# First attention: the products for the row maxima from 32-row tiles, four heads in four row groups, issued in pairs

### What does this kernel compute?

```python
# H = 16 heads of HEAD_DIM = 8, b = 8 blocks of s = 512 tokens
qkv = (layernorm(x) @ w_qkv).reshape(b, s, 3, N_HEADS, HEAD_DIM)
q, k, v = jnp.moveaxis(qkv, 2, 0)
scores = jnp.einsum('bqhd,bkhd->bhqk', q, k) * HEAD_DIM ** -0.5
attn = softmax(scores, axis=-1)
out = jnp.einsum('bhqk,bkhd->bqhd', attn, v).reshape(b, s, d) @ w_proj + b_proj
x = x + out + ffn(layernorm(x))      # a mixture of experts, run before the attention
```

### What does the change do?

The products for the maxima no longer come from the 74-row stacks. Two leading parts of queries and keys (2 x 2 products of parts, 8 dimensions each) fill 32 rows, and four heads lie in the four 32-row groups of the partitions. For this each block stores eight more pieces to DRAM (`leading`), and each octet gathers two more tiles (`ql`, `kl`). The units of `score` are ordered so that four heads of one token tile follow each other, and `score` and `shifted` are issued two and two instead of in turn. The shifted products, which make the probabilities, still use all parts. The tile `split` now lies in the second half of the new tile, and `xa` and `C3T` in a part of `qs`.

```diff
--- before.py
+++ after.py
@@ -40,6 +40,10 @@
 
 OCT = 8
 LOADS = PARTS * PARTS + PARTS + 1
+QUAD = 4
+TERMS = 4
+RG = P // QUAD
+LEADS = 2
 EARLY = 20
 ROWS = PARTS * PARTS * HD
 
@@ -110,6 +114,15 @@
                          qk_parts[bass.ds(b, 1), 0, heads, a].rearrange("a h d n -> (a d) h n")).then_inc(s, 16)
 
     sp.dma_start(qs[ROWS:ROWS + 2, par, heads, :], m["zero"][:, None, :].broadcast_to([2, OCT, NTOK])).then_inc(s, 16)
+
+
+def gather_leading(sp, m, b, par, o):
+
+    s = m["lead_loaded"][par][o]
+    quads = slice(o * OCT // QUAD, (o + 1) * OCT // QUAD)
+    for x, t in enumerate((m["ql"], m["kl"])):
+        rows = m["leading"][b, x, quads] if isinstance(b, int) else m["leading"][bass.ds(b, 1), x, quads].rearrange("a q p n -> (a q) p n")
+        sp.dma_start(t[:, par, quads, :], rows.rearrange("q p n -> p q n")).then_inc(s, 16)
 
 
 def prepare_and_mix(nc, ctx, m):
@@ -149,8 +162,9 @@
     ve, sd, r0, nt_, rstd = (sb(n, [P, NTILE]) for n in ("ve", "sd", "r0", "nt_", "rstd"))
     shift = sb("shift", [P, NTILE])
     x_high, x_low = sb("x_high", [P, 2, NTOK], F32R), sb("x_low", [P, 2, NTOK], F32R)
-    split = sb("split", [P, 2, PARTS, NTOK], BF16)
-    xa = sb("xa", [DA, NTOK])
+    split = m["lead"][:, :, 1, 0:PARTS, :]
+    spare = m["qs"][:, 1, :, :].bitcast(F32).rearrange("p h n -> p (h n)")
+    xa, C3T = spare[0:DA, 0:NTOK], spare[0:L + 1, NTOK:2 * NTOK]
     Z = sb("Z", [P, NT * NR, L])
     Zr = sb("Zr", [P, NT * NR, L])
     mx = sb("mx", [P, NT * NR, 8])
@@ -159,7 +173,6 @@
     Mk = sb("Mk", [P, NT * NR, L])
     Sm = sb("Sm", [P, NT * NR])
     C = sb("C", [P, 3, NT * NR, L])
-    C3T = sb("C3T", [L + 1, NTOK])
 
     banks = ctx.enter_context(nc.psum_tensor("banks0", [P, 8, NTOK], F32))
     prep_bank = [banks[:, 0, :], banks[:, 1, :]]
@@ -183,7 +196,7 @@
     rstd_ready = sem("rstd_ready")
     h_bank_t, h_bank_g, h_bank_x = h_bank[:, 0:P], h_bank[:, P:2 * P], h_bank[:, 2 * P:3 * P]
     NPROJ = 3
-    STORES = 16 * 2 * PARTS
+    STORES = 16 * 2 * (PARTS + TERMS)
 
     JOBS = []
     for i in range(NTILE + LAG):
@@ -255,6 +268,11 @@
                     sp.wait_ge(parts_ready, 2 * b + 1 + w)
                     for c in range(PARTS):
                         sp.dma_start(qk_parts[b, w, :, c], split[:, w, c, :]).then_inc(parts_stored, 16)
+                    for c in range(2):
+                        for k in range(2):
+                            at = (2 * c + k if w == 0 else 2 * k + c) * HD
+                            to = m["leading"][b, w].rearrange("q (j r) n -> (q j) r n", j=QUAD)[:, at:at + HD, :]
+                            sp.dma_start(to, split[:, w, c, :]).then_inc(parts_stored, 16)
                 if b == 0:
                     sp.wait_ge(stacks_clear, 1)
                 if b < BLOCKS // 9:
@@ -265,8 +283,10 @@
                     for par in range(2):
                         sp.dma_start(m["ks"][ROWS:ROWS + 2, par, :, :], m["one"][:, None, :].broadcast_to([2, H, NTOK])).then_inc(ones_put, 16)
                     sp.wait_ge(parts_stored, STORES)
+                    gather_leading(sp, m, 0, 0, 0)
                     for o in range(2):
                         gather_stacks(sp, m, 0, 0, o)
+                    gather_leading(sp, m, 0, 0, 1)
             sp.wait_ge(parts_stored, STORES * NB)
             sp.wait_ge(ones_put, 32)
             sp.wait_ge(rows_clear, 16 * 2 * (BLOCKS // 9))
@@ -436,7 +456,8 @@
             def first_maximum(u):
 
                 v.wait_ge(m["s_full"], u + 1)
-                v.tensor_reduce(m["mx"][:, 0, u:u + 1], prep_bank[u % 2], AX.X, ALU.max).then_inc(m["s_free"], 1)
+                at = (u // (QUAD * NT) * QUAD + u % QUAD) * NT + u // QUAD % NT
+                v.tensor_reduce(m["mx"][:, 0, at:at + 1], prep_bank[u % 2], AX.X, ALU.max).then_inc(m["s_free"], 1)
 
             def prepare(b, s):
                 if s == 4:
@@ -707,14 +728,14 @@
             def first_scores(u):
 
                 if u == 0:
-                    pe.wait_ge(m["stack_loaded"][0][0], 16 * LOADS)
-                    pe.wait_ge(ones_put, 32)
+                    pe.wait_ge(m["lead_loaded"][0][0], 16 * LEADS)
                 if u < 2:
                     pe.wait_ge(bank_free[u], 4 * NB)
                 else:
                     pe.wait_ge(m["s_free"], u - 1)
-                h, t = u // NT, u % NT
-                mm(prep_bank[u % 2], m["qs"][0:ROWS + 2, 0, h, t * P:(t + 1) * P], m["ks"][0:ROWS + 2, 0, h, :]).then_inc(m["s_full"], 1)
+                quad, t, j = u // (QUAD * NT), u // QUAD % NT, u % QUAD
+                g = slice(j * RG, (j + 1) * RG)
+                mm(prep_bank[u % 2], m["ql"][g, 0, quad, t * P:(t + 1) * P], m["kl"][g, 0, quad, :]).then_inc(m["s_full"], 1)
 
             def prepare(b, s):
                 if s == 1:
@@ -774,13 +795,11 @@
     sb = lambda n, s, d=F32: ctx.enter_context(nc.sbuf_tensor(n, s, d))
     sem = lambda n: ctx.enter_context(nc.semaphore(n))
     x_all, v_all, ident = m["x_all"], m["v_all"], m["ident"]
-    qk_parts = m["qk_parts"]
-    QUAD = 4
     UNITS = OCT * NT
     STEPS = UNITS // QUAD
     LEAD = 3
 
-    qs, ks, vw, zero, one = m["qs"], m["ks"], m["vw"], m["zero"], m["one"]
+    qs, ks, ql, kl, vw = m["qs"], m["ks"], m["ql"], m["kl"], m["vw"]
     wproj = sb("wproj", [P, P])
     identb = sb("identb1", [P, P], BF16)
     probs = sb("probs", [P, 2, QUAD, NTOK])
@@ -799,7 +818,7 @@
     o_bank, misc = banks[:, 6, :], banks[:, 7, :]
 
     w_loaded, w1_loaded, w2_loaded, filled = sem("w_loaded1"), sem("w1_loaded"), sem("w2_loaded"), sem("filled1")
-    stack_loaded = m["stack_loaded"]
+    stack_loaded, lead_loaded = m["stack_loaded"], m["lead_loaded"]
     m_loaded = [sem("m_loaded0"), sem("m_loaded1")]
     v_ready, moments = sem("v_ready"), sem("moments")
     s_full, s_free = m["s_full"], m["s_free"]
@@ -860,6 +879,7 @@
                 if more2:
 
                     ge(sp, e_full, 2 * UNITS * b)
+                    gather_leading(sp, m, b + 1, 1 - pb, o)
                     gather_stacks(sp, m, b + 1, 1 - pb, o)
                 if more1:
                     put_maxima(b + o, (pb + o) % 2, 1 - o)
@@ -902,7 +922,8 @@
                     v.wait_ge(s_full, n + 1)
                     if u == 0:
                         ge(v, m_split, 2 * b + o - 1)
-                    v.tensor_reduce(mx[:, o, u:u + 1], s_bank[slot(par, o, u)], AX.X, ALU.max).then_inc(s_free, 1)
+                    at = (s // NT * QUAD + j) * NT + s % NT
+                    v.tensor_reduce(mx[:, o, at:at + 1], s_bank[slot(par, o, u)], AX.X, ALU.max).then_inc(s_free, 1)
 
             def split_maxima(b, o):
 
@@ -1025,19 +1046,25 @@
             def mm(out, lhsT, rhs, start=True, stop=True):
                 return nc.tensor.matmul(out, lhsT, rhs, start=start, stop=stop)
 
+            def loads(n, b, par):
+
+                return 16 * n * (b // 2 + 1) if isinstance(b, int) else 8 * n * (b - par + 2)
+
             def score(b, par, o, s, js=range(QUAD)):
 
                 if s == 0 and js[0] == 0:
-                    pe.wait_ge(stack_loaded[par][o], 16 * LOADS * (b // 2 + 1) if isinstance(b, int) else 8 * LOADS * (b - par + 2))
+                    pe.wait_ge(lead_loaded[par][o], loads(LEADS, b, par))
+                quad, t = o * OCT // QUAD + s // NT, s % NT
                 for j in js:
                     u = s * QUAD + j
-                    h, t = o * OCT + u // NT, u % NT
+                    g = slice(j * RG, (j + 1) * RG)
                     ge(pe, s_free, readers(par, o, b, u))
-                    mm(s_bank[slot(par, o, u)], qs[0:ROWS + 2, par, h, t * P:(t + 1) * P], ks[0:ROWS + 2, par, h, :]).then_inc(s_full, 1)
+                    mm(s_bank[slot(par, o, u)], ql[g, par, quad, t * P:(t + 1) * P], kl[g, par, quad, :]).then_inc(s_full, 1)
 
             def shifted(b, par, o, s, js):
 
                 if s == 0 and js[0] == 0:
+                    pe.wait_ge(stack_loaded[par][o], loads(LOADS, b, par))
                     pe.wait_ge(m_loaded[o], 16 * (b + 1))
                 t = s % NT
                 for j in js:
@@ -1102,15 +1129,15 @@
                 begin = isinstance(b, int) and b == 0 and o == 0
                 n = 2 * b + o
                 for s in range(STEPS):
-                    for j in range(QUAD):
+                    for js in ((0, 1), (2, 3)):
                         if s < STEPS - LEAD:
                             if more1:
-                                score(b + o, (pb + o) % 2, 1 - o, s + LEAD, [j])
+                                score(b + o, (pb + o) % 2, 1 - o, s + LEAD, js)
                         elif more2:
-                            score(b + 1, 1 - pb, o, s + LEAD - STEPS, [j])
-                        shifted(b, pb, o, s, [j])
-
-                        if j == 1:
+                            score(b + 1, 1 - pb, o, s + LEAD - STEPS, js)
+                        shifted(b, pb, o, s, js)
+
+                        if js[0] == 0:
                             if s > 0:
```

(4 more changed lines are left out.)

### What did one profiled run look like?

How to read it: one execution, slowest core, us unless ns; L and a number is a source line. 1 busy time by engine, 2 the same in 40 slices (tenths; PEclk the granted TensorE clock), 3 DMA queues, 4 the chain that set the end, 5 groups by cost and what they waited for, 6 DMA issues and landing times. The chain is left out here.

```text
span 1087.5 us, 16646 instructions
## 1 busy us (share of the span) xinstructions
PE 898.4 (83%) x4904; PEld 513.5 (47%) x4904; DVE 832.4 (77%) x1880; ACT 674.2 (62%) x1472; POOL 416.0 (38%) x349
## 2 busy tenths in 40 slices
PE   3899999998899999999999999769898888881112
PEld 1577777775223333333333333247667866771001
DVE  5667666677878888887888887259689837968987
ACT  4788777875267777776777777656335765773120
POOL 4487877876240000000000000000577708854881
PEclk9799999999689999999999999979998999996555
DMA  4333331150612323222222220000013532541222
GB/s 147 74 74 74 74 74 30 48 103 1 196 34 42 63 41 55 46 46 46 45 45 45 45 47 2 1 19 2 27 47 109 145 88 35 121 82 35 29 31 82
DMA packets 80465, 63.78 MB, mean 59 GB/s; under 512 B 8114, under 2 KB 76800, under 8 KB 80128
## 3 DMA queue, kind: packets, MB, share of 16 engines
q1 hardware_dynamic: 69120, 54.39, 22.4%
q0 software_dynamic: 11264, 8.43, 4.4%
HBM read 37.74 MB, written 24.46 MB: 57 GB/s over the span
## 5 line engine op out<-in xcount | busy, mean ns | idle before, releaser
L905 DVE TENSOR_REDUCE mx<-banks 128x1 f32<-128x512 f32 x492 | 311.1, 684 | 57.2 <-PE banks L1026 56.0
L985 ACT ACTIVATE probs<-banks 128x512 f32<-128x512 f32 x512 | 274.0, 602 | 121.1 <-PE banks L1026 121.0
L1026 PE MATMUL banks<-ks,qs 74*128 74x512 bf16 x492 | 195.1, 399 | 2.2 <-DVE identb L895 1.4
L1026 PE MATMUL banks<-qs,ks 74*128 74x512 bf16 x512 | 194.1, 386 | 2.6 <-ACT probs L985 2.4
L1026 PE MATMUL banks<-probs,vw 128*32 128x512 f32 x1024 | 138.5, 613 | 14.3 <-ACT oT L991 12.6
L1403 POOL DMA_INDIRECT x_all<-ys,index x64 | 121.6, 1899 | 71.4 <-DMA ys<-yg 49.0
L541 ACT ACTIVATE w<-banks,C 128x128 f32<-128x128 f32 x384 | 109.6, 374 | 50.8 <-PE banks L621 50.0
L1026 PEld LDWEIGHTS banks<-ks,qs 74*128 74x128 bf16 x492 | 48.3, 98 | 156.0 <-DVE mx L905 118.1
L875 POOL COPY vw<-v_all 128x512 f32<-128x512 f32 (+1 forms) x8 | 4.9, 611 | 293.6 <-PE banks L1026 292.2
L1390 POOL DMA_INDIRECT xs<-rows,index x64 | 74.0, 1156 | 83.7 <-DVE gate_hi L1517 64.9
L314 POOL TENSOR_TENSOR w<-w 128x512 f32<-128x512 f32 x64 | 82.0, 1280 | 51.6 <-ACT w L541 45.5
(11 more groups left out here) (240 smaller groups left out, 1681.5 us busy)
## 6 DMA issues: line engine op xcount, KB each, us to landing
ks<-qk_parts SPq DMA_DIRECT2D x48, 192.0 KB
qs<-qk_parts SPq DMA_DIRECT2D x144, 64.0 KB
qk_parts<-split SPq DMA_DIRECT2D x48, 128.0 KB, 2.4
xs<-zrow SPq DMA_DIRECT2D x10, 580.5 KB, 7.6
xg<-xs SPq DMA_DIRECT2D x22, 258.0 KB, 3.4
ys<-yg SPq DMA_DIRECT2D x22, 256.0 KB, 2.4
w<-in_w SPq DMA_DIRECT2D x2, 2048.0 KB, 12.6
x_all<-in_x SPq DMA_DIRECT2D x8, 256.0 KB, 6.5
```

What stands on the lines that cost most here:

```text
L905: v.tensor_reduce(mx[:, o, u:u + 1], s_bank[slot(par, o, u)], AX.X, ALU.max).then_inc(s_free, 1)
L985: act.activation(probs[:, s % 2, j, :], e_bank[slot(par, o, s * QUAD + j)], ACT.Exp, scale=SCALE).then_inc(exp_done, 1)
L1026: return nc.tensor.matmul(out, lhsT, rhs, start=start, stop=stop)
```

### How long did it take before?

| what | before |
|---|---|
| median of 3 runs | 1090.89 us (1089.68 to 1090.93) |
| time of the profiled execution | 1089.2 us |
| its span | 1087.5 us |
| TensorE (PE) matmul busy | 898.4 us, 83% |
| VectorE (DVE) busy | 832.4 us, 77% |
| ScalarE (ACT) busy | 674.2 us, 62% |
| GpSimd (POOL) busy | 416.0 us, 38% |
| mean granted TensorE clock | 0.922 of full speed |

### What was predicted before the run?

TensorE was taken to set the pace in the first attention, down to VectorE's floor. Saving 0.44 us less 0.36 us a step over 128 steps gave 10 us, taken as 13 us: 1078 us, range 1050 to 1101.

### Did it help?

Slower: a run takes 2.1% more time than it did.

The changed kernel is slower: 1115.07 us median (1107.74 to 1130.93) against 1090.91 us, a ratio of 1.0213 with the interval 1.0146 to 1.028. Timed again later, beside other runs of the kernel before, it took 1133.5 us median (1122.87 to 1140.23) against 1091.04 us, ratio 1.0357 (1.0289 to 1.0424).

A forecast was written before the change was run, and what follows sets the result against it.

The forecast's parts named there:

- two of four starts go, less three changes of shape: Attention step: pairs streaming together save 0.44 us, three added changes of tile shape cost 0.36 us, net 0.08 us.
- the saving as a shorter step in all 128 steps: Attention: net 0.08 us x 128 steps = 10 us, more if row tiles are entered more cheaply; taken as 13 us.
- a floor of 2.73 us: Attention step of 3.19 us without VectorE's idle time, 31.7 of 220 us: the least a step could take.
- the bank wait: Attention pairs: the second product waits for its bank; one of two alternatives behind a step longer by 0.07 us.
- the late weights: Attention pairs: weights not loaded ahead across a change of shape; at 0.17 us a change, step 0.07 us longer.
- way to the slower side: Attention: weights not loaded ahead or a bank wait; step grows 0.07 us, kernel about 1100 us; slower given 0.25.
- The stores and gathers, charged nothing: New transfers go to a queue with slack; no wait in the rows names a transfer, so no cost.

### Why was the prediction wrong?

**The main cause of the measured outcome is TensorE's clock, which no step of the prediction had.** It forecast 1078 us, faster, by adding durations at full clock, and put the time at half clock at nothing more than before. Both kernels lose the full clock at 280 to 285 us, while TensorE waits at the turn from the mixture to the attention. The kernel before has it back at about 307 us. With the 32-row products (row tiles) it came back at about 394 us in one trace and 331 us in another, although TensorE was busy 99.00 of 99 us (30.00 of 30 us) at a granted clock of 0.50, and a step, four units of the attention, took 4.88 us instead of about 3.2 us. With the products of the first two blocks taken from the old 74-row stacks, and all others from row tiles, the clock was back at 307 us and the kernel took 1096.71 us in the median of nine, with a ratio of 1.0057 to before, where the changed kernel had taken 1115.07 and 1133.5 us. With all products from the stacks, still in pairs, it was back at about 307 us too. With only the early ones, those within the mixture, from the stacks it wasn't (about 327 us). In the three traces without row tiles in the first block the clock stayed low for 27 us; in five with them (two of the changed kernel, three of variants of it) it stayed low for 44 to 48 us four times and for 109 us once. So it is the row tiles in the attention that delay it.

**In two traces a later fall of the clock became long as well.** In the middle of the attention it falls in the kernel before too, for about 4 us. In one trace of the changed kernel it stayed down from 518 to 566 us, and with only the early products from the stacks from 515 to 562 us. In the other trace of the changed kernel it was back after 3 to 4 us, and in three traces with row tiles in these blocks it didn't fall there, so row tiles don't always prolong such a fall, and that they did it in the two isn't shown by a run of its own. The 33.6 us of the trace with the long second fall over before (1121.1 - 1087.5 us) come from: the later first exponential 3.6, the rest of the first block with its low clock 7.6, two blocks at full clock 1.6, the two blocks around the second fall 6.7 + 12.4, the remainder 1.7 us. In the other trace it is 4.6 + 31.9 + 5.2 = 41.7 us, for the later start, the first block and all that follows.

**Without this loss the kernel would still not have become faster, by an estimate from these traces.** About 4 us at the start of the exponentials and 6 us in eight blocks at full clock, both explained below, make 1090.9 + 10 = 1101 us. With 7.6 us in the first block, as with the return at 331 us, and no long second fall it is about 1108 us, which fits the two shortest executions (1107.74 and 1108.80 us, not traced). In these the clock would be less than half of the loss; in both traces it is most of it.

**The step "two of four starts go, less three changes of shape" was nearly right in its terms.** It expected 0.44 - 0.36 = 0.08 us less in each step, at 0.12 us for a change of the array's shape. At full clock a pair of row tiles takes 0.32 us where two products took 0.43 us, and the shifted pair behind it 0.54 instead of 0.43 us, because a change of shape now stands behind it; an undisturbed step is 0.32 + 0.54 + 0.32 + 0.53 + 1.00 = 2.71 us against 2.83 us before. So row tiles streamed together here, and the three changes took back some 0.32 of the 0.44 us: 0.12 us less, in a step that waits for nothing. The 0.10 us have the size of one weight load (0.09 to 0.11 us): before, weights are loaded one product ahead, and behind a change of shape the first load starts together with its product. The Trainium skill's page "TensorEngine Tiling (Array Packing)", section "Tiling Modes", says that changing the tiling mode drains the engine; the 0.10 us on each pair would fit that as well, and no run here parts the two.

**What failed at full clock is the term that takes the saving as a shorter step in all 128 steps, down to a floor of 2.73 us at which VectorE would have no idle time.** The products for the maxima write to a ring of three PSUM banks, which VectorE's maxima make free. Products issued two and two need two free banks at once, and TensorE works in order. A block has 16 steps, and 10 of them have a second pair that takes 0.57 or 0.63 us instead of 0.32 us, because it waits for VectorE; six of these were 2.82 to 2.89 us long before and are 3.02 us now, four were 3.35 and are 3.45 us. In the other six, transpositions or the projection stand between the two pairs, the second pair takes 0.32 us, and the step did become shorter by 0.11 to 0.12 us (3.27 to 3.16 us, one 3.72 to 3.60 us). With VectorE's maxima cut to half of the columns the wait all but went (0.37 instead of 0.63 us), and the value products then waited longer for ScalarE: 2.88 us for a step of 3.02 us, and a block of 50.49 us, about the 50.57 us before. The floor itself was read from the 31.7 us idle before the maxima alone; all of VectorE's idle time there is 220 - 187.13 = 32.9 us, which makes 2.71 us and changes nothing. The order in pairs, with the old products, cost 1.73 us a block (52.30 against 50.57 us); the row tiles gave back 1.0 us, and 0.75 us a block remained, about 6 us in eight blocks. The prediction named the bank wait and the late weights only as its way to the slower side. The section "Restrictions and Gotchas" of the same page of the Trainium skill says that row tiling raises the pressure on PSUM's banks. The trace agrees: in the same order a plain step's second pair was 0.31 us longer than its first with row tiles, and 0.09 us with the old products.

**The early products weren't in the sum.** Within the mixture one of them and the three wide products behind it take 1.21 us (239.20 to 240.41 us) instead of 0.92 us (238.32 to 239.24 us): a row tile alone between wide products has no partner to stream with and changes the shape twice. Twenty times 0.29 us is 5.8 us; 3.6 to 4.6 us of it reached the first exponential, and they went when the early ones came from the stacks again (295.24 us, against 295.25 us before).

**The stores and gathers, charged nothing, cost nothing that can be seen ahead of the attention:** with all of them kept and the old products, the first exponential came at 295.49 us, against 295.25 us before. Within the blocks their cost wasn't measured apart from that of the pairs.

Open is what the chip takes into account when it raises the clock, and why the delay differs between executions of one kernel. A try to bring the clock back by added full-height products settled nothing: they delayed the first exponential by 12.5 us, the clock returned at about 325 us, and the kernel took 1113.07 us. Open too is why, with the first two blocks from the stacks and row tiles in the other six, three of nine executions took 1153.97 to 1164.89 us, at a mean granted clock of 0.856 to 0.859: the relief of the first blocks was not reliable, and whether row tiles were the reason isn't shown.

### What carries over to other kernels?

Before products are packed into row tiles, look at where the granted clock falls in the profile, and ask with what products the engine will stand there when it should rise again: a packing that is nearly neutral at full clock cost 7.6 to 31.9 us in one block here. A saving in one engine's starts counts only if its buffers let the next start come earlier; products issued two and two want two free banks, and here a ring of three gave them without a wait only where other work stood between the pairs. A packed product that stood alone between wide ones paid for two changes of shape and saved nothing.

### What did the runs show of the hardware that had not been expected?

TensorE can be busy without a gap and stay at half clock: 99.00 of 99 us in one trace (295 to 394 us, 0.50), while a stream with 74-row products in the same order got the full clock back at about 307 us. A short fall of the clock, about 4 us in the kernel before, became one of some 48 us (518 to 566 us) in one of two traces of the changed kernel, which made two blocks of 51.32 us take 60.30 and 62.92 us. A change of the array's shape cost about 0.10 us in each pair at full clock, and 0.29 us for a way in and out around a single product. Behind such a change the first weight load started together with its product, where it had stood one product ahead in a stream of one shape.
